# Tiles of half 1 spread over more quads of half 0, one-hots made a quad ahead, the places of half 1 cut in three, both halves' quads in one loop

## The diff under test

Of the tiles of half 1, 4 instead of 8 come ahead of the first quad of half 0; the other 28 are spread over the first 19 quads instead of the first 12, in part between `up` and `down` and in part after them. VectorE makes their one-hots ahead of the product of the quad before. The places of half 1 are counted in three pieces on TensorE (`counts_for`, `ranks_for`, `places_for`) between tiles 24, 27 and 29 of half 0, and VectorE's share comes after its last one-hot of half 0. `owners_of` is cut in two (`past_of`), and both engines have the first part at tile 8. The quads of both halves are one sequence on ScalarE and TensorE, so that the last two `down` of half 0 stand between the first quads of half 1. Each quad of half 0 has one more matmul (`stay_warm`), of 512 columns, whose result is overwritten. The return of half 0 runs over 18 quads from the fifth instead of 16 from the fourth. The diff leaves out the cuts within `places_for`.

```diff
@@ -68,12 +68,14 @@
 ROW = 2 * C + 3
 ROW_STRIDE = 2 * C + 4
 MISC_BANK, SORT_PAIR, HOTT_BANKS, Y_BANK, XT_BANK = 3, 2, (6, 7), 6, 7
-OWNERS_AFTER, ROUTE_AFTER, PLACES_AFTER = 4, 14, 26
-UPFRONT, SORT_STEPS = 8, 12
+PAST_AFTER, OWNERS_AFTER, ROUTE_AFTER = 8, 17, 14
+COUNTS_AFTER, RANKS_AFTER, PLACES_AFTER = 24, 27, 29
+UPFRONT, SORT_STEPS = 4, 19
+FILLERS = 1
 XG_RING, YS_RING, YL_RING = 4, 8, 8
 SPLIT_RING = 4
 ACC_BANKS, HOTT_TAIL, OUT_BANKS = (4, 5), (0, 1), (2, 3)
-RET_START, RET_STEPS, BACK_LAG = 3, 16, 3
+RET_START, RET_STEPS, BACK_LAG = 4, 18, 3
 ADD_LAG = 6
 TURN = 4
 OUT_AT = {2: 0, 5: 1, 8: 2, 11: 3, 15: 4, 23: 5, 31: 6}
...
@@ -356,7 +358,11 @@
         def sorts_in(i):
 
             left = HT - UPFRONT
-            return range(HT + UPFRONT + left * i // SORT_STEPS, HT + UPFRONT + left * (i + 1) // SORT_STEPS) if i < SORT_STEPS else ()
+            return range(HT + UPFRONT + left * i // SORT_STEPS, HT + UPFRONT + left * (i + 1) // SORT_STEPS) if i < SORT_STEPS else range(0)
+
+        def halves_of(tiles):
+
+            return tiles[0:len(tiles) // 2], tiles[len(tiles) // 2:]
 
         block = ctx.enter_context(nc.Block())
 
@@ -567,7 +573,7 @@
             for t in range(HT):
                 sorted_out(t)
                 hott_out(t)
-                if t == PLACES_AFTER:
+                if t == COUNTS_AFTER:
                     gap_exponential(1)
                     load_table(ACT.Silu)
             for n in range(UPFRONT):
...
 
-            for k in range(HALVES):
-                tokens_out(OCTETS * k)
-                for i in range(NQ + DOWN_LAG):
-                    if i % 2 == 0 and i // 2 + 1 < OCTETS:
-                        tokens_out(OCTETS * k + i // 2 + 1)
-                    if i < NQ:
-                        gate(NQ * k + i)
-                    if i >= DOWN_LAG:
-                        y_out(NQ * k + i - DOWN_LAG)
-                    if k == 0:
-                        for n in sorts_in(i):
-                            sorted_out(n)
-                    else:
-                        for m in tiles_in(i, RET_START, RET_STEPS):
-                            high_part(m)
+            tokens_out(0)
+            for q in range(HALVES * NQ + DOWN_LAG):
+                k, i = q // NQ, q % NQ
+                first, second = halves_of(sorts_in(q))
+                if k < HALVES:
+                    gate(q)
+                for n in first:
+                    sorted_out(n)
+                if q >= DOWN_LAG:
+                    y_out(q - DOWN_LAG)
+                if k < HALVES and i % 2 == 0 and OCTETS * k + i // 2 + 1 < HALVES * OCTETS:
+                    tokens_out(OCTETS * k + i // 2 + 1)
+                for n in second:
+                    sorted_out(n)
+                if k == 1:
+                    for m in tiles_in(i, RET_START, RET_STEPS):
...
                 if k:
                     pe.wait_ge(owner_done, k)
-                misc = bank[MISC_BANK]
                 for c in range(CHUNKS):
                     for j in range(2):
                         last = nc.tensor.matmul(misc[:, c:c + 1], chosen[:, k, j, EC * c:EC * (c + 1), :].rearrange("p e t -> p (e t)"), ones[:, 0:1],
@@ -771,23 +784,28 @@
                 last.then_inc(counts_ps, 1)
                 for j in range(2):
                     nc.tensor.matmul(bank[0], below, chosen[:, k, j, :, :].rearrange("p e t -> p (e t)"), start=(j == 0), stop=False)
...
@@ -822,15 +840,21 @@
 
             pe.wait_ge(id16_set, 2)
             pe.wait_ge(in_perm, 16)
+            counts_for(0)
+            ranks_for(0)
             places_for(0)
             for t in range(HT):
-                if t == OWNERS_AFTER:
+                if t == PAST_AFTER:
                     owners_for(0)
+                if t == COUNTS_AFTER:
+                    counts_for(1)
+                if t == RANKS_AFTER:
+                    ranks_for(1)
                 if t == PLACES_AFTER:
                     places_for(1)
-                    owners_for(1)
                 sort_tile(t)
                 turn_hots(t, t)
+            owners_for(1)
             for n in range(UPFRONT):
                 sort_tile(HT + n)
...
@@ -856,6 +880,11 @@
 
                 return w_all[:, bass.ds(e, 1), a * HID:a * HID + width].rearrange("p o n -> p (o n)")
 
+            def stay_warm(count, spare):
+
+                for _ in range(count):
+                    nc.tensor.matmul(spare, ident16[:, :], perm[:, 0:BLK], start=True, stop=True)
+
             def up(k, i, experts):
                 q, n = NQ * k + i, OCTETS * k + i // 2
                 if i % 2 == 0:
@@ -864,6 +893,8 @@
                 for a, first_bank, out_done, in_use in ((0, 0, h1_done, silu_done), (2, 2, h2_done, hid_done)):
                     if q >= 2:
                         pe.wait_ge(in_use, q - 1)
+                    if a == 0 and k == 0:
+                        stay_warm(FILLERS, bank[first_bank + q % 2])
                     for b in range(QUAD):
                         dst = bank[first_bank + q % 2][:, b * P:(b + 1) * P]
                         nc.tensor.matmul(dst, of_expert(experts[(i % 2) * QUAD + b], a, HID).bitcast(F16), tokens[:, b, :, :], start=True, stop=False)
...
@@ -903,26 +934,30 @@
             pe.wait_ge(owner_done, HALVES)
             pe.wait_ge(wsplit, 3)
             pe.wait_ge(hott_done, HT)
-            for k in range(HALVES):
-                if k:
-                    pe.wait_ge(wcol_done, HALVES * HT)
-                experts = {0: owners(OCTETS * k)}
-                transpose_tokens(OCTETS * k)
-                for i in range(NQ + DOWN_LAG):
-                    if i % 2 == 0 and i // 2 + 1 < OCTETS:
-                        experts[i // 2 + 1] = owners(OCTETS * k + i // 2 + 1)
-                        transpose_tokens(OCTETS * k + i // 2 + 1)
-                    if i < NQ:
-                        up(k, i, experts[i // 2])
-                    if i >= DOWN_LAG:
-                        down(NQ * k + i - DOWN_LAG, experts[(i - DOWN_LAG) // 2])
-                    if k == 0:
-                        for n in sorts_in(i):
-                            sort_tile(n)
-                    else:
-                        for m in tiles_in(i, RET_START, RET_STEPS):
-                            if m >= BACK_LAG:
-                                back_to_tokens(m - BACK_LAG)
+            experts = {0: owners(0)}
+            transpose_tokens(0)
+            for q in range(HALVES * NQ + DOWN_LAG):
+                k, i = q // NQ, q % NQ
+                n = OCTETS * k + i // 2
+                first, second = halves_of(sorts_in(q))
+                if k < HALVES:
+                    up(k, i, experts[n])
+                for t in first:
+                    sort_tile(t)
+                if q >= DOWN_LAG:
+                    before = q - DOWN_LAG
+                    down(before, experts[OCTETS * (before // NQ) + before % NQ // 2])
+                if k < HALVES and i % 2 == 0 and n + 1 < HALVES * OCTETS:
+                    experts[n + 1] = owners(n + 1)
+                    transpose_tokens(n + 1)
+                for t in second:
+                    sort_tile(t)
+                if k == 1:
+                    if i == 0:
+                        pe.wait_ge(wcol_done, HALVES * HT)
+                    for m in tiles_in(i, RET_START, RET_STEPS):
+                        if m >= BACK_LAG:
+                            back_to_tokens(m - BACK_LAG)
             for m in range(HT - BACK_LAG, HT):
                 back_to_tokens(m)
...
@@ -1159,10 +1194,13 @@
                 step(nc.vector.tensor_tensor(first_w[:, :, :], first_w[:, :, :], is_first, ALU.mult))
                 nc.vector.tensor_tensor(w_loc[:, k, :, :], w_loc[:, k, :, :], first_w[:, :, :], ALU.add).then_inc(wloc_done, 1)
 
-            def owners_of(k):
+            def past_of(k):
 
                 step(nc.vector.tensor_copy(block_end[:, k:k + 1], bank[MISC_BANK][0:E, 5:6]))
                 nc.vector.tensor_scalar(past[:, k, :], slot_iota[0:E, 0:SLOT_BLOCKS], block_end[:, k:k + 1], None, ALU.is_ge).then_inc(past_done, 1)
+
+            def owners_of(k):
+
                 dve.wait_ge(owner_ps, k + 1)
                 nc.vector.tensor_scalar(owner[:, k, 0:SLOT_BLOCKS], bank[MISC_BANK][0:1, 2 * P:2 * P + SLOT_BLOCKS], float(E - 1), None, ALU.min).then_inc(owner_done, 1)
...
@@ -1175,19 +1213,22 @@
                     logits_out(1)
                 if t == 2:
                     experts_of_groups(0)
-                if t == OWNERS_AFTER + HOTS:
+                if t == PAST_AFTER:
+                    past_of(0)
+                if t == OWNERS_AFTER:
                     owners_of(0)
                 if t == ROUTE_AFTER:
                     route(1)
-                if t == PLACES_AFTER:
-                    sort_places(1)
-                    owners_of(1)
-                    experts_of_groups(1)
                 one_hots(t)
+            sort_places(1)
+            past_of(1)
```

(45 more changed lines are left out.)

## What the kernel has to compute

```python
def _L0_ffn_ref(x, gate_w, gate_b, w1, w2, w3):
    logits = jnp.einsum('bsd,de->bse', x, gate_w) + gate_b
    probs = jax.nn.softmax(logits, axis=-1)
    top_probs, top_idx = jax.lax.top_k(probs, 2)
    top_probs = top_probs / jnp.sum(top_probs, axis=-1, keepdims=True)
    dispatch = jnp.sum(jax.nn.one_hot(top_idx, n_experts, dtype=x.dtype) * top_probs[..., None], axis=-2)
    h1 = jnp.einsum('bsd,edh->bseh', x, w1)
    h2 = jnp.einsum('bsd,edh->bseh', x, w2)
    hidden = jax.nn.silu(h1) * h2
    expert_out = jnp.einsum('bseh,eho->bseo', hidden, w3)
    return jnp.einsum('bseo,bse->bso', expert_out, dispatch)
...
x = x + _L0_conv_ref(_ln_c(x), L0_conv_w_in, L0_conv_w_out, L0_conv_bin_weights)
t = _to_tokens(x)
t = t + _L0_ffn_ref(_ln_t(t), L0_ffn_gate_w, L0_ffn_gate_b, L0_ffn_w1, L0_ffn_w2, L0_ffn_w3)
```

## Where the time went without the edit

| | before |
|---|---|
| time, median of 3 runs | 467.33 us (464.56 to 467.99) |
| the profiled execution's own time | 460.52 us |
| its span, first to last instruction | 458.7 us |
| TensorE busy (matmul / weight load) | 337.7 us, 74% / 273.3 us, 60% |
| VectorE, ScalarE, GpSimd busy | 265.0, 224.3, 190.0 us |
| mean granted TensorE clock, of full speed | 0.682 |
| chain that ended last, by engine | PE 49%, DVE 28%, issue 10%, ACT 6%, DMA 4% |

### One profiled run, no edit

How to read it: one execution, slowest core, us unless ns; L and a number is a source line. 1 busy time by engine, 2 the same in 40 slices (tenths; PEclk the granted TensorE clock), 3 DMA queues, 4 the chain that set the end, 5 groups by cost and what they waited for, 6 DMA issues and landing times.

```text
span 458.7 us, 8416 instructions
## 1 busy us (share of the span) xinstructions
PE 337.7 (74%) x2564; PEld 273.3 (60%) x2564; DVE 265.0 (58%) x576; ACT 224.3 (49%) x484; POOL 190.0 (41%) x165
## 2 busy tenths in 40 slices
PE   4676669854567743568887899978999999667665
PEld 4544448723455332457676797768778887555553
DVE  2958575879794576133333342203566662589995
ACT  4682745623567254444434444334555553256563
POOL 1187013402678235433333380007765400287770
PEclk9859785555555655555656669976999899555555
DMA  8999100000112104112222223342545432133321
GB/s 272 279 326 386 56 0 1 1 0 12 38 50 56 28 21 128 40 29 73 64 57 65 67 69 87 74 99 74 138 105 123 95 79 43 41 75 109 91 74 53
DMA packets 55388, 39.89 MB, mean 87 GB/s; under 512 B 37660, under 2 KB 49692, under 8 KB 54708
## 3 DMA queue, kind: packets, MB, share of 16 engines
q1 hardware_dynamic: 42804, 29.25, 22.5%
q0 software_dynamic: 12384, 10.10, 9.1%
q10 hardware_dynamic: 160, 0.01, 0.0%
HBM read 20.08 MB, written 19.14 MB: 85 GB/s over the span
## 4 chain that ended last, share of the span: by engine, by line
PE 49%; DVE 28%; issue 10%; ACT 6%; DMA 4%; POOL 2%; SPq 1%; DVEq 0%; ACTq 0%; POOLq 0%
PE banks L878 11%; PE banks L870 8%; PE banks L869 8%; PE banks L808 6%; PE banks L843 4%; DVE tok L1146 4%; DVE tok L1144 3%; DVE chosen L1210 2%; DVE cand L1204 2%; DMA xs<-sorted_y,back 2%; PE banks L891 2%; ACT xs L554 2%; PE banks L678 1%; ACT wcol L555 1%; DVE ct L966 1%
## 5 line engine op out<-in xcount | busy, mean ns | idle before, releaser
L1289 POOL DMA_INDIRECT sorted_x<-xs,addr x64 | 75.6, 1181 | 99.4 <-ACT xs L554 69.4
L1295 POOL DMA_INDIRECT xs<-sorted_y,back x64 | 75.0, 1172 | 97.1 <-issue 82.5
L1197 DVE SCALAR_TENSOR_TENSOR power<-banks,fold 128x512 f32<-128x512 f32 x46 | 31.8, 691 | 123.8 <-PE banks L870 107.9
L870 PE MATMUL banks<-shared,w_all 128*128 128x128 f16 x368 | 78.7, 255 | 0.0
L869 PE MATMUL banks<-shared,w_all 128*128 128x128 f16 x368 | 77.3, 255 | 0.1
L808 PE MATMUL banks<-shared,tok 128*76 128x131 f16 x256 | 40.0, 307 | 44.5 <-ACT wcol L555 25.1
L554 ACT CAST xs<-banks 76x512 f16<-76x512 f32 x64 | 37.2, 581 | 66.5 <-PE banks L808 66.1
L878 PE MATMUL banks<-w_all,power 128*128 x368 | 60.9, 318 | 4.6 <-ACT enh L593 2.1
L878 PEld LDWEIGHTS banks<-w_all,power 128*128 128x128 f32 x368 | 54.6, 228 | 10.2 <-issue 9.7
L808 PEld LDWEIGHTS banks<-shared,tok 128*76 128x76 f16 x256 | 27.4, 172 | 55.7 <-DVE tok L1146 40.4
L820 PE MATMUL banks<-ident,tok 128*76 128x128 f16 x256 | 40.3, 311 | 17.7 <-ACT w_raw L561 6.9
(11 more groups left out here) (175 smaller groups left out, 534.5 us busy)
## 6 DMA issues: line engine op xcount, KB each, us to landing
sorted_x<-zeros SPq DMA_DIRECT2D x2, 2944.0 KB, 30.8
w_raw<-sorted_x SPq DMA_DIRECT2D x22, 256.0 KB, 4.0
sorted_y<-filt SPq DMA_DIRECT2D x96, 32.0 KB
sorted_y<-enh SPq DMA_DIRECT2D x88, 32.0 KB, 1.8
w_raw<-in_L_ffn_w SPq DMA_DIRECT2D x5, 512.0 KB, 15.7
xs<-in_x SPq DMA_DIRECT2D x8, 256.0 KB, 5.3
out<-cen_sq SPq DMA_DIRECT2D x8, 256.0 KB, 2.7
shared<-in_t_fwd SPq DMA_DIRECT2D x1, 1024.0 KB, 8.0
```

Of the source, the lines that this page charges most:

```text
L870: last = nc.tensor.matmul(dst, of_expert(experts[(i % 2) * QUAD + b], a + 1, HID).bitcast(F16), tokens[:, b, :, :], start=False, stop=True)
L1289: nc.gpsimd.indirect_dma_start(out=sorted_x[k].rearrange("(g s) c -> g (s c)", s=GRP), out_offset=bass.IndirectOffsetOnAxis(ap=addr[:, k, ...
L1295: nc.gpsimd.indirect_dma_start(out=yl[m % YL_RING], out_offset=None, in_=sorted_y[k].rearrange("(g s) c -> g (s c)", s=GRP), in_offset=bas ...
```

## Measured

The edit saved 9.5% of the run time.

The changed kernel takes 421.52 us, the median of four runs (420.6 to 422.46); the kernel before took 465.94 us over its four runs (463.99 to 467.99). The ratio is 0.9046, with a 95% interval of 0.8995 to 0.9098: faster. The profiled execution has a span of 419.9 us, 38.8 us less than the 458.7 us before; the medians differ by 44.4 us, as the profiled execution before took 460.52 us, less than its median.

A forecast was written before the change was run, and what follows sets the result against it. Up to half 0's last quad the kernel was taken as bound by TensorE's in-order stream, waiting and mostly at half clock. Savings of 13, 20 and 4 us sum to 37: 467 - 37 = 430 us, range 414 to 448.

The forecast's parts named there:

- Half 0, priced at the matmul rate of a full clock: Quads of half 0: 35 matmuls each at 0.123 us, 96 us in all, 23 us less if the clock rises; counted as 20.
- joining the halves: At the seam between half 0 and half 1: about 4 us saved.
- The wait of 1.6 us: First twelve quads of half 0: each pair of tiles waits, 1.6 us for a one-hot in the row shown.
- The start of the quads, 13 us: Before the quads of half 0: past flags, places of half 1 and tiles run ahead together save 13 us.
- Four tiles fewer ahead of the quads: Ahead of half 0's first quad: four tiles of half 1 instead of eight, so the quads start 5.7 us earlier.
- The past flags: Half 0, before the quads: TensorE's 3.6 us wait, asked at tile 4 but made at tile 10; both now at tile 8.
- The places of half 1: Before the quads: run as one block with 3.6 us of waiting for their last step; now spread between tiles.
- VectorE's part: VectorE's share of the places of half 1 was to hide behind tiles 29 to 31.
- From there to the end I expect little change: From the last quad of half 0 to the kernel's end: little change expected.
- The way to the other side, late scatters holding up half 1's first load,: Later last scatter holds half 1's first load and stores behind it; TensorE empties, 474 us; slower by over 1%: 0.04.

## Afterwards

### Why the prediction was right, and where its steps were off

The forecast was 430 us, from a sum of 37 us, with a range of 414 to 448; the time is 421.5 us, and the span fell by 38.8 us. The direction and the range held, but the terms did not all hold. That the sum comes so near to the fall of the span is in part luck: the stages up to half 1 won 48.8 us where 37 were counted, and half 1 and the end gave 10 us back where nothing was counted.

**Main cause.** Half 0 fell from 118.6 to 87.0 us, because TensorE no longer stands at the tiles of half 1, and so can make use of the full clock that it then gets; 3.9 of the 31.6 us are two third-weight steps that moved behind its end. It takes two things together. With the tiles in their new places but the one-hots made late again, half 0 took 118.4 us; with the one-hots made ahead in the kernel before and nothing else changed, 105.7 us; with both, 87.0 us. In the kernel before, from 190 to 255 us, the matmuls of the tiles waited 4.7 us for one-hots and 8.3 us for ScalarE, 1.3 us a quad; after, they do not wait. By an estimate from these figures the waits of twelve quads are 16 of the 27.7 us that are left, and third-weight matmuls of 1.10 us instead of 1.96 in the ten of these quads that have them are at most 9 us.

**Half 0, priced at the matmul rate of a full clock: right in direction, too small, and half wrong in reason.** The step took 35 matmuls a quad at 0.123 us, the rate of quads without tiles, and came to 23 us less "if the clock rises"; it counted 20, and added 4 for joining the halves; measured 31.6. The clock did rise (1.00 in the stretches shown), and the stream ran faster than priced: 140 matmuls in 15 us, 0.107 us each. The 4 us for joining the halves did not show as a gain: with the halves in two loops again, half 1 as before, the kernel took 418.2 us, against 421.5. The wait of 1.6 us from which the step started is not that of most quads: its row stands in the second quad, ahead of the first third-weight matmuls, and from the third quad to 255 us a tile's matmuls waited at most 0.74 us for a one-hot.

A full clock by itself wins next to nothing: with dummy matmuls in the waits of the kernel before the clock was 1.00 and half 0 still took 117.6 us. The Trainium skill, page "TensorE: Matmul & The Clock Gate", section "HAM oscillation — how this bites in real kernels", describes a slow kernel in which waits for DMA between bursts of matmuls send the clock down to 1.2 GHz. Here the waits are for VectorE and ScalarE; the trace agrees that the clock is lower with them (0.61 from 240 to 255 us before, 1.00 in half 0 after), but raising the clock alone gained about 1 us. Once the waits are gone the clock should count: at half clock the third-weight matmuls of a quad would take 0.86 us more, which makes an estimate of 16 us over 19 quads; no run separated that.

**The start of the quads, 13 us: too small, measured 17.2.** Four tiles fewer ahead of the quads were put at 5.7 us; with all eight put back the quads started 5.9 us later. The past flags were put at 3.6 us, and the tile that stood behind them starts 3.9 us earlier (117.80 to 113.92 us), of which 0.5 us was there before the tiles began. The places of half 1 are the mis-sized term: 3.6 us, the length of one of their waits. They held up all tiles from 151.11 to 163.60 us. The first tile of half 1 came at 175.85 us before and at 164.51 after, 11.3 us earlier; less the 3.9 us, the places and what VectorE had to do around them gave about 7.5 us. VectorE's part did not hide behind the last tiles of half 0, as the step had it: the first one-hot of half 1 comes behind it, and TensorE still waits 2.49 us for that.

**"From there to the end I expect little change": wrong.** Half 1 takes 95.4 us instead of 85.9, and gives back 9.5 of the 48.8 us that the stages ahead of it won (17.2 and 31.6). Of the 9.5 us, 3.9 are the two third-weight steps of half 0 that now lie in it, and 5.6 are loss. With half 1 in its own loop in the old order again, 3.4 us of the 5.6 are gone in its trace; the 3 us between the medians of the two kernels are not settled. In the changed kernel a stall begins soon after GpSimd's gathers start (271.07 us), with ScalarE idle for 4.54 us and TensorE at half clock from 288.5 to 290.2 us.

**The way to the other side, late scatters holding up half 1's first load,** did not come: TensorE takes the first tokens of half 1 at 257.16 us with only 0.41 us of idle time ahead of them.

### What to carry to other kernels

When the slower engine's product is needed in the middle of a fast in-order stream, make it one step ahead and put the consumers apart in the stream, each behind other work. Over the same quads of half 0, the lead alone won 12.9 us, the new places without the lead nothing, and both together 27.7 us. Before counting on a higher clock, fill the waits with dummy work: if the time stays, the waits are the bound, and the clock counts only once they are gone. And cut two kernels at the same work before comparing stages: joining the loops of both halves seemed to save 3.9 us in half 0, which was work that had moved on into half 1.

### What the runs showed of the hardware that was not expected

A full clock for a whole stage can be worth next to nothing: 1.00 instead of about 0.6 in the quads with tiles moved half 0 from 118.6 to 117.6 us.

The matmuls of the first two weights, 16 of the 28 of a quad, gained nothing from the clock in these stretches of the changed kernel: they start 0.107 us apart at a clock of 0.50 (288.58 to 290.19 us), and about 0.12 us apart at 1.00 (273.42 and 273.55 us). Right behind a filler, at 1.00, the first ten are 0.055 us apart (205.85 to 206.35 us).

```profile
273.42 0.23 PE L900 MATMUL banks<-shared,w_all 128*128 128x128 f16 x1
273.55 0.23 PE L901 MATMUL banks<-shared,w_all 128*128 128x128 f16 x1
...
288.69 0.31 PE L901 MATMUL banks<-shared,w_all 128*128 128x128 f16 x1
288.80 0.31 PE L900 MATMUL banks<-shared,w_all 128*128 128x128 f16 x1
```

One delay stays open. In the changed kernel the rows give the third-weight matmuls of a quad from 275.23 to 276.33 us, yet ScalarE's copy of their bank begins at 279.80 us, and the profile names no engine for its 4.54 us of idle time. It comes as the first gathers run beside loads and stores. The kernel without fillers has it too (4.66 us), and with the halves in two loops again it is 3.07 us; in the kernel before, ScalarE's longest wait in the first 19 us after its gathers start is 2.17 us, for TensorE. Part of the semaphore records of that stretch is missing, and no run was made to find its cause.
